# Attention's prologue with its two batches in the other order, the maxima's rows moved to Sync, and an expert's first bias load moved

**Trace summary.** One profiled execution on the slowest core, in us unless ns is written; L12 is line 12 of the kernel. 1 busy time (PEld: TensorE's weight loads), 2 busy tenths in 40 slices (PEclk: granted clock), 3 DMA queues, 4 the chain that ended last, 5 costly groups with the idle time before them and its releaser, 6 DMA issues. The chain is left out here.

```text
span 2056.1 us, 27795 instructions
## 1 busy us (share of the span) xinstructions
PE 1994.7 (97%) x10113; PEld 1383.2 (67%) x10113; DVE 1416.9 (69%) x2118; ACT 1278.0 (62%) x2203; POOL 267.2 (13%) x286
## 2 busy tenths in 40 slices
PE   7999999999999999999999998999999979999997
PEld 5888888745545445454454446888888858888886
DVE  6776775677777777777777755777777635566565
ACT  4444543557777777777777766777777645566554
POOL 3000000031222222222222100000000000010000
PEclk9999999999999999999999999999999999999999
DMA  3344558874555555544445321322221163333441
GB/s 112 108 115 162 175 179 242 243 212 93 109 109 108 114 113 115 109 108 109 109 108 124 112 65 37 89 88 88 88 88 62 52 250 144 144 144 144 154 153 52
DMA packets 136808, 253.44 MB, mean 123 GB/s; under 512 B 23392, under 2 KB 87648, under 8 KB 132704
## 3 DMA queue, kind: packets, MB, share of 16 engines
q1 hardware_dynamic: 128864, 226.45, 40.1%
q0 software_dynamic: 7680, 25.17, 3.6%
q10 hardware_dynamic: 128, 0.03, 0.0%
HBM read 143.81 MB, written 107.24 MB: 122 GB/s over the span
## 5 line engine op out<-in xcount | busy, mean ns | idle before, releaser
L885 DVE TENSOR_REDUCE a_nmax<-a_sm 128x1 f32<-128x1024 f32 x512 | 603.7, 1220 | 179.9 <-PE a_sm L905 179.6
L1172 ACT ACTIVATE p_shared<-a_st 128x512 f32<-128x512 f32 x1024 | 556.9, 597 | 237.8 <-PE a_st L1200 236.7
L1215 PE MATMUL a_pv<-p_shared,a_va 128*32 128x512 f32 x2048 | 272.5, 604 | 0.0
L1200 PE MATMUL a_st<-a_qf,a_kf 121*128 121x512 f32 x704 | 252.9, 438 | 4.1 <-PEq L1239 2.4
L1200 PEld LDWEIGHTS a_st<-a_qf,a_kf 121*128 121x128 f32 x704 | 119.1, 189 | 197.4 <-ACT p_shared L1172 186.5
L905 PE MATMUL a_sm<-a_kf,a_qf 120*128 120x512 f32 x704 | 200.8, 402 | 1.9 <-PEq L252 1.8
L2262 DVE SCALAR_TENSOR_TENSOR x_h_lo<-x_hid,x_wts,x_h_hi 128x512 fp32r<-128x512 f32 x128 | 95.7, 750 | 141.3 <-ACT x_h_hi L2217 141.3
L2384 PE MATMUL x_h_ps<-x_v_hi,x_w 128*128 128x512 f32 x512 | 183.0, 399 | 2.1 <-DVE x_v_lo L2254 1.3
L2398 PE MATMUL x_y_ps<-x_h_hi,x_w 128*128 128x512 f32 x512 | 182.2, 397 | 2.6 <-DVE x_h_lo L2262 2.6
L2213 ACT ACTIVATE x_hid<-x_h_ps,x_bias 128x512 f32<-128x512 f32 x128 | 88.4, 691 | 143.4 <-PE x_h_ps L2384 143.4
L905 PEld LDWEIGHTS a_sm<-a_kf,a_qf 120*128 120x128 f32 x704 | 130.6, 191 | 38.6 <-issue 7.4
(11 more groups left out here) (332 smaller groups left out, 3395.0 us busy)
## 6 DMA issues: line engine op xcount, KB each, us to landing
x_w<-w_d SPq DMA_DIRECT2D x31, 1024.0 KB, 9.2
rel_d<-p_shared SPq DMA_DIRECT2D x12, 2048.0 KB, 11.6
a_qf<-rel_d SPq DMA_DIRECT2D x22, 512.0 KB
a_qf<-rel_d SPq DMA_DIRECT2D x44, 256.0 KB
c_xtok<-in_x SPq DMA_DIRECT2D x8, 1024.0 KB, 6.0
va_d<-c_va SPq DMA_DIRECT2D x16, 512.0 KB, 4.8
a_va<-va_d SPq DMA_DIRECT2D x32, 256.0 KB, 15.5
a_w_st<-in_L_ffn_W POOLq DMA_DIRECT2D x32, 256.0 KB, 4.3
```

Source lines behind the costliest of these rows:

```text
L885: nc.vector.tensor_reduce(nmax[:, h, t:t + 1], sm[k % 2][:], axis=AX.X, op=ALU.max, negate=True).then_inc(sm_read, 1)
L1172: nc.scalar.activation(probs[:, t % 2, h, half * HALF:(half + 1) * HALF], st[half][:], ACT.Exp).then_inc(exp_done, 1)
L1200: nc.tensor.matmul(st[half][:], kf[j][0:ROW_M + 1, h, t * P:(t + 1) * P], qf[j][0:ROW_M + 1, h, 2 * t // TT, half * HALF:(half + 1) * HALF ...
L1215: m = nc.tensor.matmul(pv[32 * h:32 * h + 32, cols], va[j][:, t, h, :], probs[:, t % 2, h, cols], start=t == 0, stop=t == TT - 1, skip_gro ...
```

**Timings so far.**

| | before |
|---|---|
| time, median of 3 runs | 2059.66 us (2057.95 to 2066.83) |
| profiled execution's own time | 2057.85 us |
| its span | 2056.1 us |
| TensorE matmul busy | 1994.7 us, 97% |
| VectorE busy | 1416.9 us, 69% |
| ScalarE busy | 1278.0 us, 62% |
| GpSimd busy | 267.2 us, 13% |
| granted TensorE clock, whole span | 0.99 |

**Reference program.**

```python
# first attention: 8 heads of size 8, 1024 tokens
logits = jnp.einsum('bnid,bnjd->bnij', qf, kf)
logits = logits + rel_w + rel_h          # relative logits by column and by row
weights = jax.nn.softmax(logits, axis=-1)
attn = jnp.einsum('bnij,bnjd->bnid', weights, vf)
...
# experts: two of eight per image
h = gelu(jnp.einsum('nd,edf->enf', xf, W1) + b1[:, None, :])
y = jnp.einsum('enf,efd->end', h, W2) + b2[:, None, :]
out = jnp.einsum('ne,end->nd', w_dense, y)
out = layer_norm(out + x, gamma, beta)
```

**Patch.** In the prologue the set by columns (`RELS[0]`, rounded into `a_hl`) comes first and the set by rows (`RELS[1]`, into `p_q_all` and `a_kf2`) second. Eight tiles of logits come ahead of the first piece, the first set has two tiles per piece, the second three tiles per two pieces, and no filler follows. Sync transfers the maxima's rows of group 0, two heads ahead of the store of the first set and two behind it; ScalarE did so before, at its end. The wait for the second set's store, and the ones row of the third key buffer that is written after it, move out of the prologue to the next block; GpSimd writes that of the second key buffer instead of ScalarE. In the experts the first bias is loaded behind the first quarter of the first weights, and the weighing of the second layer's bias moves behind some of VectorE's first splits.

```diff
--- before.py
+++ after.py
@@ -871,9 +871,9 @@
                 sp.dma_start(va[j][:].rearrange("p t h c -> p (t h c)")[:, cols], va_d.rearrange("b g p c -> (b g) p c")[n, :, cols]
                              ).then_inc(va_loaded[j], 16)
 
-        def maxima(sp, n, j, whole):
-
-            for h in range(HG):
+        def maxima(sp, n, j, whole, heads=range(HG)):
+
+            for h in heads:
                 for half in range(2):
                     if half == 0:
                         sp.wait_ge(sm_read, units_before(n) + unit_at[whole]["turn", 0, h | 1, 0] + 1)
@@ -929,22 +929,21 @@
         RELS = [(wh, GROUPS - 1) for wh in range(2)]
         RU = W // 4
         BANKS = 3
-        TURNS = (1, 0)
+        TURNS = (0, 1)
         rels = [("rel", i, n) for i in range(len(RELS)) for n in range(RU)]
         passes = [("logits", 0, t) for t in range(AHEAD)] + [("pass", s, None) for s in range(STEPS)]
-        AT, WARM = (4, 14), 4
-        order = passes[:2]
-        for k, p in enumerate(passes[2:]):
-            if k < AT[0]:
-                order += [("warm", k, i) for i in range(WARM)]
-            elif not any(at <= k <= at + RU for at in AT):
-                order += [("warm", k, i) for i in range(2)]
-            for i, at in enumerate(AT):
-                if at <= k < at + RU:
-                    order.append(("rel", i, k - at))
-                if at < k <= at + RU:
-                    order.append(("rest", i, k - at - 1))
-            order.append(p)
+        ALONE, WARM = 8, 3
+        order, left = passes[:2], passes[2:]
+        for k in range(2, ALONE):
+            order += [("warm", k, i) for i in range(WARM)] + [left.pop(0)]
+        for i, extra in ((0, lambda n: 1), (1, lambda n: 1 - n % 2)):
+            for n in range(RU):
+                order += [("rel", i, n), left.pop(0)]
+                if n:
+                    order.append(("rest", i, n - 1))
+                order += [left.pop(0) for _ in range(extra(n))]
+            order.append(("rest", i, RU - 1))
+        order += left
         pieces = [step[:3] for step in order if step[0] in ("rel", "rest")]
         piece = lambda what, i, n: pieces.index((what, i, n)) + 1
         rel_stored = [sem(f"a_rel_stored{r}") for r in range(len(RELS))]
@@ -979,36 +978,31 @@
                 load_v(sp, 0, 0)
                 sp.wait_ge(built[1], 1)
                 load_keys(sp, kq_d, 1, kf[1], loaded[1])
+                load_v(sp, 1, 1)
+                maxima(sp, 0, 0, True, range(0, 2))
+                store_relative(0)
+                maxima(sp, 0, 0, True, range(2, HG))
                 store_relative(1)
-                store_relative(0)
-                load_v(sp, 1, 1)
                 sp.wait_ge(rel_stored[0], 32)
 
             @block.gpsimd
             def _(pool):
                 make_identity(nc, pool, ident[:], made)
+                for h in range(HG):
+                    last = nc.gpsimd.tensor_copy(kf[1][:, h].rearrange("p (a n) -> p a n", a=2), group.both_halves)
+                last.then_inc(built[1], 1)
                 double_queries(pool, 1, 1)
-                pool.wait_ge(rel_stored[1], 32)
-                for h in range(HG):
-                    last = nc.gpsimd.tensor_copy(kf[BUFS - 1][:, h].rearrange("p (a n) -> p a n", a=2), group.both_halves)
-                last.then_inc(built[BUFS - 1], 1)
 
             @block.scalar
             def _(act):
                 for what, i, n in order:
                     if what in ("rel", "rest"):
                         r = TURNS[i]
-                        if (what, i, n) == ("rel", 1, 0):
+                        if (what, i, n) == ("rel", 0, 0):
                             act.wait_ge(first_stored, 32 * 6)
                         act.wait_ge(rel_done, piece(what, i, n))
                         to = hl_hi[r] if what == "rel" else hl_lo[r]
                         nc.scalar.activation(rel_target(to, RELS[r][0], n), rel_ps[(i * RU + n) % BANKS][:], ACT.Copy).then_inc(rel_read, 1)
-                    if (what, i, n) == ("rest", 0, RU - 1):
-                        for h in range(HG):
-                            last = nc.scalar.activation(kf[1][:, h].rearrange("p (a n) -> p a n", a=2), group.both_halves, ACT.Copy)
-                        last.then_inc(built[1], 1)
-                maxima(act, 0, 0, True)
-
             @block.vector
             def _(dve):
                 dve.wait_ge(made, 1)
@@ -1071,6 +1065,8 @@
                 def load(n, j):
                     if not (isinstance(n, int) and n < BUFS):
                         sp.wait_ge(pv_done, n * 2 * TT - 4 * TT + 4)
+                    if n == BUFS - 1:
+                        sp.wait_ge(rel_stored[1], 32)
                     load_queries(sp, kq_d, rel_d, n, qf[j], doubled_loaded[j], loaded[j])
                     load_v(sp, n, j)
                     if isinstance(n, int) and n == BUFS - 1:
@@ -1143,6 +1139,11 @@
                 first.constants(pool)
                 for n in range(NG - 1):
                     load_weights(2 * n)
+                    if n == 0:
+                        pool.wait_ge(rel_stored[1], 32)
+                        for h in range(HG):
+                            last = nc.gpsimd.tensor_copy(kf[BUFS - 1][:, h].rearrange("p (a n) -> p a n", a=2), group.both_halves)
+                        last.then_inc(built[BUFS - 1], 1)
                     if n + 2 < NG:
                         double_queries(pool, n + 2, (n + 2) % BUFS)
                     split_weights(2 * n)
@@ -2130,8 +2131,10 @@
                         if first and k == 0:
                             for f in range(FC):
                                 sp.dma_start(bits(w[s][:, k, 0:2, :, tile(f)]), w_d[e, :, 0:2, :, tile(f)]).then_inc(first_loaded[f], 16)
-                        sp.dma_start(bias[s][:, k], bias_d[e]).then_inc(small_loaded[s][k], 16)
-                        if not first or k:
+                                if f == 0:
+                                    sp.dma_start(bias[s][:, k], bias_d[e]).then_inc(small_loaded[s][k], 16)
+                        else:
+                            sp.dma_start(bias[s][:, k], bias_d[e]).then_inc(small_loaded[s][k], 16)
                             sp.dma_start(bits(w[s][:, k, 0:2]), w_d[e, :, 0:2]).then_inc(w_loaded[s][2 * k], 16)
                         sp.dma_start(bits(w[s][:, k, 2:4]), w_d[e, :, 2:4]).then_inc(w_loaded[s][2 * k + 1], 16)
                     if not first:
@@ -2261,6 +2264,8 @@
                             dve.wait_ge(hhi_ready, n * UNITS + k + 1)
                             nc.vector.scalar_tensor_tensor(h_lo[k % HB][:], hid[k % GB][:], wts[:, n, e:e + 1], bits(h_hi[k % HB][:]),
                                                            ALU.mult, ALU.subtract).then_inc(h_split, 1)
+                            if n == 0 and k == FC + 1:
+                                weigh_bias(0, 0)
                         if what == "sum":
 
                             dve.wait_ge(y_done, n * UNITS + (k + 1) * (UNITS // 2) + HB)
@@ -2362,7 +2367,6 @@
                 dve.wait_ge(product_done, 3)
                 nc.vector.tensor_copy(wts[:].rearrange("p b k -> p (b k)"), spread).then_inc(chosen, 1)
                 dve.drain()
-                weigh_bias(0, 0)
                 all_images(dve, run)
 
             @block.tensor
```

**Predicted.** The prediction took the prologue to be bound by the pair of TensorE and VectorE. From 2059.7 us it took off 4.5 us for the prologue and 2 us for the experts, giving 2053.2 us, range 2047.5 to 2059.

**Outcome.** The edit hardly moved the run time (-0.45%).

The changed kernel takes 2052.2 us, the median of 8 runs (2050.5 to 2054.28), against 2061.34 us of the kernel before in 8 runs (2057.95 to 2069.45). The ratio is 0.9955 with a 95% interval of 0.9938 to 0.9972: about 9 us faster. (The 2059.66 us that the forecast starts from is the median of three of those 8 runs.)

What follows compares the result with a forecast made beforehand.

Steps and rivals of the forecast that it cites:

- Spreading gains 5 to 6 of the 9 us that VectorE waits in the dense bursts.: Prologue: pieces spread over 28 tiles, first set hidden almost wholly, second in part, gain 5 to 6 of 9 us.
- Both end conditions leave together, and Sync holds the block about 1 us beyond VectorE.: Prologue's end: VectorE's last reduction and Sync's 10.3 us store wait go together; issuing the last store costs about 1 us.
- Group 2's loads come later but in time.: Block after the prologue: group 2's loads start later behind the store, but are first needed near a 48 us period's end.
- The experts' start gives 2 us, the rest going to a wait for weights.: Experts' start: VectorE's 8.53 us bias wait and TensorE's 2.63 us split wait go; 2 us gained, rest to weights.
- A late store starves the loads and TensorE falls to a low clock, 2064 us.: Next block: second set's store delays group 2's loads, some 10 us lost against 6 gained; no separate chance given.

**Why the prediction was right, and where its sizes were wrong.**

The prediction was 2053.2 us with a range of 2047.5 to 2059; measured were 2052.2 us, against 2061.34 us before. Its direction and mechanism held. Two of its terms were mis-sized, in opposite directions: the prologue was forecast at 4.5 us and gave 7.4, the experts' start at 2 us and gave about 1 or less. That the total came out within 1 us is therefore partly luck. The forecast also took its 6.5 us from 2059.66 us, the median of three runs; over eight runs the kernel before took 2061.34 us, and the change gave 9.1 us.

The main cause of the outcome is the prologue of the first attention. It shrinks from 56.95 to 49.52 us, and with the prologue's part alone, the experts left as they were, the kernel took 2049.06 us, a ratio of 0.9941 (0.9924 to 0.9959). Two things make this gain, and it needs both: pieces of relative logits are spread over 28 tiles, so that VectorE is fed without a break, and the last store is waited for in the next block. With the pieces put back into dense bursts and all else kept, the kernel took 2067.48 us, a part of which is a fallen clock; the one of its two bursts that ran at the full clock took about 2.5 us more than the same pieces spread.

- **"Spreading gains 5 to 6 of the 9 us that VectorE waits in the dense bursts."** Too little. VectorE's last reduction came 56.67 us after the block's start before (427.66 - 370.99) and 48.19 us after it in the changed kernel (418.90 - 370.71): 8.5 us. The prediction had the second set hidden only in part; there VectorE waits no more than 0.2 to 0.45 us once in two or three tiles. VectorE's waits before its reductions and two small copies add up to nearly the same: 12.3 us before and 4.0 us after. Some 1.6 us of the 8.5 lie in the first eight tiles alone, where before there were four fillers a tile and then the first pieces; for this stretch the prediction counted almost nothing. The other 6.9 us stand against its 5 to 6. This is the step that missed: the size of the spread's gain, not its kind.
- **"Both end conditions leave together, and Sync holds the block about 1 us beyond VectorE."** Right. Sync still waits for the last piece and issues the last store, and the block ends 1.33 us after VectorE's last reduction instead of 0.28 us, so 8.5 us become 7.4 us. That the store must not be waited for was shown directly: with that one wait put back, the prologue took 60.28 us and the kernel 2061.95 us, no faster than before. The 1 us that the prediction took off for the block's end was right.
- **"Group 2's loads come later but in time."** Right. The loads begin at 433.45 instead of 428.00 us, and yet the last copy ahead of self-attention begins 7.4 us sooner than before, against 7.7 us at the prologue's end; no more than 0.3 us is given back in 16 groups.
- **"The experts' start gives 2 us, the rest going to a wait for weights."** The waits that go and the one that comes are as forecast; the size is wrong. The wait for the bias (8.53 us of VectorE) did end, and TensorE's first output product came with 1.37 us of waiting instead of 2.63 us; but behind it stands a wait of 0.86 us for the second expert's weights. From the experts' block to the end the new code takes 397.9 to 398.6 us in six profiles and the old code 399.0 us in the one profile where the clock held. With the experts' part alone the kernel took 1.0007 times as long as before (0.9995 to 1.0018). By the profiles it is worth 0.4 to 1.1 us, by the times nothing that can be measured. The wait of 2.63 us that the prediction went by is not the same in every execution of the old code: with only the prologue changed it was 1.57 us, against 0.81, 0.95 and 1.37 us in three profiles of the new code. And in the profile of before the granted clock was 0.70 just behind it, which is lost there beside the wait.
- **"A late store starves the loads and TensorE falls to a low clock, 2064 us."** It did not happen. The clock did matter, elsewhere.

What the sum did not have is TensorE's clock. The dense bursts are long stretches in which TensorE is the bound, so a granted clock of 0.5 there counts in full: 2.99 us a tile instead of 1.60 to 1.80 us. The profile of before happened to show them at 1.00. The same prologue, profiled with only the experts changed, ran its second burst at 0.50 and took 61.72 us. With the dense order put back into the changed kernel TensorE first stood 3.6 us for a buffer, its clock fell, and the prologue took 66.6 us; begun two tiles later, 75.9 us, both bursts at 0.50. In the changed order a piece is shared by two tiles or nearly so, and VectorE is the bound; in the four profiles with it, two of them of the changed kernel itself, no window between 383 and 419 us was granted less than 1.00, although TensorE stood 0.93 us and 1.60 us for a buffer in two of them. What a fallen clock would cost there was therefore not seen. The clock may be why the two medians differ by 9.1 us where the two profiles differ by 7.0 us; how often the clock falls in a burst of the kernel before was not counted, so that stays open. The mean clock that each run lists fits it: of 38 further runs of the kernel before, the 19 that were granted 0.982 to 0.986 took 2060.85 to 2066.47 us and the 19 with 0.987 to 0.991 took 2055.3 to 2061.19 us. But it does not tell the place: the changed kernel with the store waited for again has no dense burst, and six of its ten runs were granted 0.983 to 0.986 too. The runs of the changed kernel are not free of such differences either: in its second measurement nine of ten lay between 2045.88 and 2052.41 us at a mean clock of 0.987 to 0.992, and one took 2065.53 us at 0.937.

The Trainium skill, on the page "TensorE: Matmul & The Clock Gate", Part 1, says of the warm-up at a kernel's start that it is "run-variable": the number of matmuls at the lower clock differs between runs of the same kernel. These traces show such a difference in the middle of a kernel: the handover to self-attention, the same code behind the same 1.80 us of idle, was granted 1.00 in one profile and 0.57 in another, worth 2 us.

**What to carry to other kernels.**

Spread side work over the stretch so that the engine that bounds it is never the one that carries the side work: eight pieces in a burst made VectorE wait 0.4 to 0.6 us a tile at full clock and 1.8 us at half clock, and the same pieces spread over 12 or 16 tiles instead of 8 no more than 0.2 to 0.45 us once in two or three tiles. When work is stretched to the end of a block, look at what the block's end waits for: here the spread alone, with the last store still waited for, was 3.3 us longer than the old prologue, and only moving that wait to where other work covers it made it a gain. And ahead of a gain read from one wait at the start of a stage, look for the next wait behind it: behind the bias that VectorE waited 8.53 us for, and TensorE 2.63 us, stood weights that TensorE then waited 0.86 us for, and about 1 us or less was gained.

**What the runs showed of the hardware.**

- TensorE's granted clock fell to 0.5 within busy bursts after it had stood 3.6 and 3.1 us, and stayed there for about 24 us (383 to 407 us) and over 40 us (385 to 431 us), with TensorE busy in 6.00 of 6.00 us in nearly all windows of those stretches.
- After a shorter stand of about 0.8 us it fell in one profile and held in another, with the same instructions. In the changed order it held after stands of 0.93 and 1.60 us.
- The 4 MB store issued at the prologue's end held its waiter 10.7 us with the wait put back. In the kernel before, the other set's store, also of 4 MB and waited for at the same place, held it 10.3 us.
